# Softplus in a Mamba step: (1 + e) - 1 made by ScalarE, four terms summed by TensorE, no VectorE step between

## The diff under test

The VectorE instruction that made `sp_lost` from `a_ps` and `sp_exp` is gone. ScalarE writes 1 + e to SBUF (`sp_kept`) and not to PSUM, and after ln(1 + e) runs one more activation, in place, that takes 1 away again. TensorE adds four terms and not three: -sp_kept, +sp_exp, +sp_ln, +sp_relu. Its two waits, for VectorE and for ln(1 + e), become one, for `sp_kept`.

```diff
@@ scalar, iteration
                     act.wait_ge(S["sp_exp"], pr)
                     act.wait_ge(S["sp_relu"], pr)
-                    nc.scalar.activation(a_ps[:], sp_exp[:], ACT.Identity, bias=1.0).then_inc(S["sp_one"], 1)
+                    nc.scalar.activation(sp_kept[:], sp_exp[:], ACT.Identity, bias=1.0).then_inc(S["sp_one"], 1)
                     nc.scalar.activation(sp_ln[:], sp_exp[:], ACT.Ln, bias=1.0).then_inc(S["sp_ln"], 1)
+                    act.wait_ge(S["sp_one"], pr)
+                    nc.scalar.activation(sp_kept[:], sp_kept[:], ACT.Identity, bias=minus_one[:, 0:1]).then_inc(S["sp_kept"], 1)
                 if k.end:
                     for q in range(NF):
                         hidden_piece(k, q)
@@ vector, iteration
                 if k.fresh:
                     add_big(x_xn[:, a:b], x_m[:, a:b], x_q[:, a:b], "x", F)
-                if k.prep:
-
-                    dve.wait_ge(S["sp_one"], pr)
-                    nc.vector.scalar_tensor_tensor(sp_lost[:], a_ps[:], -1.0, sp_exp[:], ALU.add, ALU.subtract
-                                                   ).then_inc(S["sp_lost"], 1)
                 if k.fresh:
                     take_big(x_m[:, a:b], x_q[:, a:b], "x", F)
                 scan_state(k, 5, 1)
@@ tensor, iteration
-                    terms = ((sp_lost, minus_ident), (sp_ln, ident), (sp_relu, ident))
-                    pe.wait_ge(S["sp_lost"], pr)
-                    pe.wait_ge(S["sp_ln"], pr)
+                    terms = ((sp_kept, minus_ident), (sp_exp, ident), (sp_ln, ident), (sp_relu, ident))
+                    pe.wait_ge(S["sp_kept"], pr)
                     for term, sign in terms:
                         last = nc.tensor.matmul(a_ps[:].rearrange(flat), sign[:], term[:].rearrange(flat),
-                                                start=term is sp_lost, stop=term is sp_relu)
+                                                start=term is sp_kept, stop=term is sp_relu)
                     last.then_inc(S["dt_sum"], 1)
```

More of the change, by code:

```diff
@@ L132, in macaron_mamba_kernel @@
         nT = sb("nT", [P, TAPS - 1 + L])
-        sp_abs, sp_exp, sp_ln, sp_relu, sp_lost = (sb(f"sp_{n}", [P, NH, L]) for n in ("abs", "exp", "ln", "relu", "lost"))
+        sp_abs, sp_exp, sp_ln, sp_relu, sp_kept = (sb(f"sp_{n}", [P, NH, L]) for n in ("abs", "exp", "ln", "relu", "kept"))
         xc = [sb(f"xc{k}", [P, NH, L]) for k in range(2)]
@@ L166, in macaron_mamba_kernel @@
         p_bn p_stats p_var p_rstd p_neg p_shift p_norm n_trans n_evac z_ps conv_ps xc_ok zs_ok bc_ps bc_ok bc_out
-        dt_ps sp_abs sp_relu sp_exp sp_one sp_ln sp_lost dt_sum dt_ok dtx_ok
+        dt_ps sp_abs sp_relu sp_exp sp_one sp_ln sp_kept dt_sum dt_ok dtx_ok
         BC_in0 BC_in1 BC_in2 BC_in3 dA_ok dA_early dBx_ok scan_ok hC_ok y_acc y3_ok y3_trans y3_evac o_ps x2_ok
```

## What the kernel has to compute

```python
x = x + 0.5 * ffn(layernorm(x), w_gate, w_up, w_down)
x = x + mamba(layernorm(x), ...)
x = x + 0.5 * ffn(layernorm(x), w_gate, w_up, w_down)

# inside mamba, after the convolution and silu gave xc (256 tokens x 256 inner channels)
xp = xc @ x_proj_w.T
dt = softplus(xp[..., :1] @ dt_proj_w.T + dt_proj_b)
dA = exp(dt * A)                      # 16 states for each channel
dBx = dt * xc * B
h_t = dA_t * h_(t-1) + dBx_t;  y_t = sum over states of h_t * C_t
```

## Baseline

| what | value |
|---|---|
| time, median of 3 runs | 808.61 us (808.39 to 808.85) |
| the profiled execution: its own time, its span | 807.56 us, 805.8 us |
| VectorE busy | 719.3 us, 89% of the span |
| TensorE busy | 581.8 us, 72% |
| GpSimd busy | 564.2 us, 70% |
| ScalarE busy | 524.9 us, 65% |
| granted TensorE clock, mean | 0.852 |
| VectorE `sp_lost` (line 768) | 16 instructions, 11.0 us busy, 686 ns each |
| ScalarE `a_ps<-sp_exp`, the 1 + e (line 558) | 16 instructions, 9.7 us busy, 607 ns each |
| ScalarE `dt<-a_ps` (line 569) | 16 instructions, 9.4 us busy; 56.5 us idle before them, ended by the sum of line 1005 |

### Its profile

How to read it: one execution, slowest core, us unless ns; L and a number is a source line. 1 busy time by engine, 2 the same in 40 slices (tenths; PEclk the granted TensorE clock), 3 DMA queues, 4 the chain that set the end, 5 groups by cost and what they waited for, 6 DMA issues and landing times. The chain is left out here.

```text
span 805.8 us, 9317 instructions
## 1 busy us (share of the span) xinstructions
PE 581.8 (72%) x2903; PEld 444.9 (55%) x2903; DVE 719.3 (89%) x1031; ACT 524.9 (65%) x1159; POOL 564.2 (70%) x382
## 2 busy tenths in 40 slices
PE   2577777778676768586787777785878868766565
PEld 1254556656564657465665556574756646556443
DVE  7334989999999999999999999999999999989733
ACT  3545767677767666767767676768676667664443
POOL 4331869686868687877778687778787787767532
PEclk9968878889898979899898989798989989787766
DMA  3005142333231513233322315132233224330000
GB/s 82 1 7 184 56 144 99 118 100 119 87 131 55 170 53 123 101 107 118 105 68 89 135 54 168 54 118 100 107 112 107 76 79 146 112 118 15 7 7 20
DMA packets 30060, 73.54 MB, mean 91 GB/s; under 512 B 3291, under 2 KB 13628, under 8 KB 30012
## 3 DMA queue, kind: packets, MB, share of 16 engines
q1 hardware_dynamic: 29024, 72.53, 26.9%
q10 hardware_dynamic: 988, 0.43, 0.2%
HBM read 70.33 MB, written 2.62 MB: 91 GB/s over the span
## 5 line engine op out<-in xcount | busy, mean ns | idle before, releaser
L368 POOL TENSOR_TENSOR hC<-hs,BC 128x1024 f32<-128x1024 f32 x128 | 359.6, 2809 | 30.0 <-DVE hs L711 29.3
L711 DVE TENSOR_TENSOR_SCAN hs<-dA_ps,dBx 128x512 f32<-128x512 f32 x176 | 211.4, 1209 | 6.0 <-ACT dA_ps L463 5.7
L463 ACT ACTIVATE dA_ps<-dt,negA 128x255 f32<-128x255 f32 x352 | 151.8, 467 | 53.5 <-DVE hs L711 53.2
L878 PE MATMUL y_ps<-ident,hC 128*128 128x128 f32 x1024 | 146.2, 290 | 16.3 <-POOL hC L368 16.1
L691 DVE TENSOR_TENSOR dBx<-BC,dtx_ps 128x1024 f32<-128x1024 f32 x128 | 152.8, 1194 | 0.0
L878 PEld LDWEIGHTS y_ps<-ident,hC 128*128 128x128 f32 x1024 | 127.4, 151 | 30.2 <-POOL hC L368 20.7
L711 DVE TENSOR_TENSOR_SCAN hs<-dA_sb,dBx 128x512 f32<-128x512 f32 x80 | 110.0, 1407 | 0.0
L892 PE MATMUL f_ps<-wguT,xqT 128*128 128x352 f32 x64 | 35.8, 651 | 62.5 <-ACT xc L521 62.5
L360 POOL TENSOR_TENSOR x_xn<-x_q,x_sc 128x256 f32<-128x256 f32 (+1 forms) x22 | 18.2, 829 | 80.6 <-DVE x_q L617 80.6
L899 PE MATMUL f_ps<-ident,h_xn 128*128 128x128 f32 (+1 forms) x128 | 24.6, 303 | 63.8 <-ACT hqT L498 50.9
L920 PE MATMUL a_ps<-nT,inT 128*128 128x256 f32 x256 | 70.4, 437 | 0.0
(11 more groups left out here) (144 smaller groups left out, 1194.3 us busy)
## 6 DMA issues: line engine op xcount, KB each, us to landing
BC<-bc_rows SPq DMA_DIRECT2D x64, 1024.0 KB, 6.0
fx<-in_L_attn_x_dram SPq DMA_DIRECT2D x16, 128.0 KB, 2.1
out_dram<-yo SPq DMA_DIRECT2D x16, 128.0 KB, 1.9
bc_rows<-bc SPq DMA_DIRECT2D x16, 32.0 KB, 1.5
in_raw<-in_L_attn_in_proj_w_dram ACTq DMA_DIRECT2D x1, 256.0 KB
sg<-in_L_ffn_w_down_dram SPq DMA_DIRECT2D x1, 176.0 KB, 4.0
sg<-in_L_ffn_w_gate_dram SPq DMA_DIRECT2D x1, 128.0 KB, 3.6
sg<-in_L_ffn_w_up_dram SPq DMA_DIRECT2D x1, 128.0 KB, 3.9
```

The lines of the kernel that those rows point to most:

```text
L368: nc.gpsimd.tensor_tensor(hC[b][:], hs[b][:], C.unsqueeze(2).to_broadcast([P, CN, NH, L]), ALU.mult).then_inc(S["hC_ok"], 1)
L463: last = nc.scalar.activation(dst[:, hh, 1:L], dt[p][:, hh, 1:L], ACT.Exp, scale=negA[:, hh, s:s + 1])
L711: nc.vector.tensor_tensor_scan(hs[s][:, j].rearrange(flat), dA.rearrange(flat), dBx[c % 2][:, j].rearrange(flat), 0.0, ALU.mult, ALU.add). ...
L878: last = nc.tensor.matmul(y_ps[:, t, hh * P:(hh + 1) * P], hC[c % RING][:, j, hh, t * P:(t + 1) * P], ident[:], is_transpose=True, start=F ...
```

## On the chip

New time over old: 1.0297, so slower.

The changed kernel takes 831.53 us (median), the kernel before 808.5 us beside it: ratio 1.0297, 95% interval 1.0279 to 1.0314, 23 us slower. The profiled execution of after took 830.95 us, with a span of 829.2 us and a mean granted clock of 0.849 (0.852 before).

The account below looks back on a forecast made before the run. The bound was taken to be the chain from ScalarE's softplus to dt and dA, without slack. Removing VectorE's step gains nothing; 1.38 us more per sequence over 14 to 16 preparations, counted as 20.5 us, gives 829 us, range 821 to 834.

Parts of the forecast that it names:

- the VectorE step that goes is worth nothing: Ahead of VectorE's wait at chunk 7's first scan: removing 0.69 us, at most 11 us in all, only lengthens that wait.
- VectorE's own list set the period: Rival: TensorE and ScalarE chain has slack; about 0.5 us per removed instruction returns, 8 us, ending at 800.5; faster: chance 0.05.
- the additions lengthen the softplus chain: From softplus to dt: an activation ahead of hqT adds 0.52 us, a fourth TensorE term 0.86, together 1.38 per sequence.
- nothing returns it: Behind VectorE's wait: its work and ScalarE's waits for scans move equally; 19 to 22 us over 14 to 16 preparations, counted 20.5.

Follow-up runs that it names:

- ScalarE's activation alone: The kernel before with one more activation on ScalarE behind ln(1 + e), into a new tile that nobody reads: 814.17 us, ratio 1.0080.
- the fourth term alone on the chain: The changed kernel with the second activation moved behind ScalarE's copies of hqT: 811.36 us, ratio 1.0038 to the kernel before.

## Afterwards

### Why the time went where it was forecast, and why the sum was right only in part

**The main cause.** The change made the kernel 23 us slower for two reasons. Its two additions lie on a chain from ScalarE's softplus over the copies of hqT, TensorE's products and the sum to dt and to dA; and with the longer chain TensorE ran more of the work that others wait for at 1.2 GHz, down projections above all. The test was to fill an idle stretch of TensorE, the one that ends with the copy of hqT, with products that nobody reads. With the stretch filled in both, the changed kernel took 808.8 us and the kernel before 800.2 us: 8.6 us of the 23 stayed, and the other 14 us went. The filling gave the changed kernel 22.7 us and the kernel before 7 to 8. In the trace it took the long down projections away, those at the low clock: 6 of 10 full ones in the changed kernel, 1 in the kernel before, none in either with the stretch filled. (A full iteration is one with 24 products in its down projection.)

The profiled executions show where in the kernel the time went, in us:

| kernel | from the start to the dt copy of the first full iteration | from there to that of the tenth | the rest |
|---|---|---|---|
| before | 275.2 | 396.7 | 134.0 |
| changed | 283.9 | 410.1 | 135.2 |
| before, stretch filled | 271.2 | 396.6 | 130.3 |
| changed, stretch filled | 280.2 | 400.1 | 129.2 |

In the full iterations the change costs 13.4 us, and 3.5 us with the stretch filled; there the filling took 10 us from the changed kernel and nothing from the kernel before. Ahead of them it costs about 9 us without the filling and with it. But with another filling (three larger products into another tile) the changed kernel needed 274.1, 400.3 and 130.3 us for the three parts: the full iterations agree, the start does not, as it is only 2.9 us longer than that of the kernel before with the stretch filled. So of what stays with the stretch filled, some 3.5 us lie in the full iterations; the larger part, in the short first ones, is not settled. (The profiled execution of the changed kernel with the stretch filled took 811.3 us and was one of its slower ones.)

**Step: the VectorE step that goes is worth nothing, since VectorE waits for dA and dt anyway.** Right. The kernel before with only that step removed took 807.96 us, ratio 1.0006 (0.9995 to 1.0017); if VectorE's own list set the period, 8 us would have come back. The step that VectorE no longer does, 11.0 us in all, turned into longer waits: those for dA grew from 5.7 to 16.4 us.

**Step: the additions lengthen the softplus chain by 0.52 us on ScalarE and 0.86 us on TensorE, 1.38 us for each sequence.** Right in place, a little short in size. From 1 + e to the dt copy it is 10.90 us in the iterations of the changed kernel at full clock and 9.42 us before: 1.48 us. The fourth term takes 0.87 us of it. The activation takes 0.61 us from start to start, not 0.52: it was read off the neighbour, which has a constant in the instruction as its bias, while the new one reads its bias from a tile. The Trainium skill, on the page "ScalarE: Activation LUTs", section "What ACT_TABLE_LOAD costs", says that a bias read from a tile of one value for each partition adds about 93 ns to an activation. The trace agrees: 722 ns on average for the new activation (the second line), 635 ns for the one beside it (ScalarE's groups in after: busy, mean ns).

```profile
L558 ACT ACTIVATE sp_kept<-sp_exp 128x512 f32<-128x512 f32 x16 | 10.2, 635 | 0.0
...
L561 ACT ACTIVATE sp_kept<-sp_kept,minus_one 128x512 f32<-128x512 f32 x16 | 11.6, 722 | 0.0
```

**Step: nothing returns it, so 14 to 16 times 1.38 us, 20.5 us, is the loss.** Wrong. Where the down projections ran at full clock, most of it came back. With the stretch filled in both kernels the softplus chain is 10.90 us against 9.43, 1.47 us longer, but the period of most full iterations is 44.74 us against 44.40: only 0.34 us longer. The stretch from the dt copy to the next 1 + e is 1.13 us shorter (33.84 against 34.97 us). The forecast had taken everything behind the wait of VectorE as rigid. Two parts of it moved, and the second, which returned most, is again a matter of the clock:

- VectorE's rounding step h_q overlapped with GpSimd's product hC before, and no longer does. The lines are of the timelines of GpSimd and VectorE, first of before, then of after.

```profile
411.68 2.35 POOL L368 TENSOR_TENSOR hC<-hs,BC 128x1024 f32<-128x1024 f32 x1
```
```profile
413.45 2.07 DVE L613 SCALAR_TENSOR_TENSOR h_q<-h_m,h_xn 128x1408 f32<-128x1408 bf16 x1
```
```profile
422.57 2.37 POOL L368 TENSOR_TENSOR hC<-hs,BC 128x1024 f32<-128x1024 f32 x1
```
```profile
426.58 1.62 DVE L615 SCALAR_TENSOR_TENSOR h_q<-h_m,h_xn 128x1408 f32<-128x1408 bf16 x1
```

  Before, hC ends at 414.03, 0.58 us after h_q began, and h_q takes 2.07 us; after, hC is over at 424.94 when h_q begins, and h_q takes 1.62 us. VectorE now gives GpSimd its input earlier, ahead of its own longer wait: hC begins 0.95 us behind the start of the dt copy (421.62), and 3.19 us behind it before (408.49). That returns 0.45 us of that iteration; over the ten full iterations h_q went from 23.0 to 16.2 us. Between the two kernels with the stretch filled it is 1.85 against 1.62 us in such an iteration, 0.23 us returned. By the Trainium skill, page "SBUF — State Buffer", section "Who interferes with whom", a VectorE instruction with two inputs in SBUF contends with a GpSimd instruction that reads SBUF. Both inputs of h_q lie there, and these lengths agree with it.

- ScalarE's waits for the gate and up products, which cross the end of a stretch at the low clock, changed with where that stretch fell. The lines are of ScalarE's timeline, first of the kernel before, then of the changed kernel, both with TensorE's stretch filled: the second and third of three waits (the first is 2.17 us in both).

```profile
429.45 0.46 ACT L490 ACTIVATE sg<-g_ps 128x352 f32<-128x352 f32 x1 [1.54 <-PE u_ps L893]
...
430.79 0.46 ACT L490 ACTIVATE sg<-f_ps 128x352 f32<-128x352 f32 x1 [0.53 <-PE a_ps L893]
```
```profile
438.34 0.46 ACT L490 ACTIVATE sg<-g_ps 128x352 f32<-128x352 f32 x1 [0.76 <-PE u_ps L890]
...
439.52 0.46 ACT L490 ACTIVATE sg<-f_ps 128x352 f32<-128x352 f32 x1 [0.38 <-PE a_ps L890]
```

  The three waits sum to 4.24 us and to 3.31 us: 0.93 us returned. So the 0.34 us is not the price of the chain at an unchanged clock. With h_q's return alone an iteration would be 1.47 - 0.23 = 1.24 us longer, an estimate from these rows, and close to the forecast's 1.38 us. It can go the other way too. With only VectorE's step removed, h_q had become shorter as well (1.62 us, from 2.07), but the waits for the gate products grew from 4.04 to 4.44 us, and the period stayed at 44.41 us (44.44 before).

**Step that was missing: the clock.** The forecast used durations of TensorE at full clock and didn't ask whether the longer chain, with a longer idle stretch of TensorE on it (2.71 to 3.32 us), would keep it. In the changed kernel a full iteration with a long down projection takes 12.46 us from 1 + e to dt, 1.56 us more than one at full clock. And behind it ScalarE waits longer for the gate and up products. The lines are of ScalarE's timeline of the changed kernel, first behind a long down projection, then behind one at full clock.

```profile
398.22 0.46 ACT L490 ACTIVATE sg<-f_ps 128x352 f32<-128x352 f32 x1 [2.17 <-PE a_ps L890]
...
400.56 0.46 ACT L490 ACTIVATE sg<-g_ps 128x352 f32<-128x352 f32 x1 [1.54 <-PE u_ps L890]
...
402.03 0.46 ACT L490 ACTIVATE sg<-f_ps 128x352 f32<-128x352 f32 x1 [0.66 <-PE a_ps L890]
```
```profile
443.36 0.47 ACT L490 ACTIVATE sg<-f_ps 128x352 f32<-128x352 f32 x1 [1.53 <-PE a_ps L890]
...
445.60 0.46 ACT L490 ACTIVATE sg<-g_ps 128x352 f32<-128x352 f32 x1 [1.44 <-PE u_ps L890]
...
446.79 0.46 ACT L490 ACTIVATE sg<-f_ps 128x352 f32<-128x352 f32 x1 [0.38 <-PE a_ps L890]
```

The waits sum to 4.37 and 3.35 us, and the granted clock was 0.50 from 394.2 to 400.9 us in the first, from 441.95 to 445.3 us only in the second. So two successive periods of 46.3 and 45.8 us are 2.6 us longer than two of 44.74 us with the stretch filled: 1.56 us for the down projection and 1.02 us for the gate products. With the stretch filled the mean period falls from 46.00 to 44.86 us. By the Trainium skill, page "TensorE: Matmul & The Clock Gate", section "What's actually happening", the clock follows how busy TensorE has been lately. That filling the stretch with useless products took the long down projections away agrees with it (none is left in the kernel before, one short one in the changed kernel).

The two misses nearly cancel: 20.5 us for the chain, of which 8.6 us stay with the stretch filled, and nothing for the clock, where 14 us went with the filling. So it is by luck that the forecast of 829 us lies close to the measured 831.5.

**What stays open.** The parts don't add: ScalarE's activation alone cost 6.5 us, the fourth term alone on the chain 3.1, VectorE's step nothing, and all together 23. Each lengthens the chain by the expected amount, so the rest probably lies in where the low clock falls, but that was not shown. What brings a given down projection to the low clock wasn't isolated either: with the idle stretch at 2.7 us, as before, and the fourth term on the chain, four of ten were long. And the filling acts on the gate products and on the short first and last iterations as well, so 14 us is the price of the clock as this filling shows it, not of the full down projections alone. The changed kernel with the stretch filled also spread from 805.4 to 812.3 us over its ten runs, and with the other filling it took 806.1 us; why its short first iterations differ was not looked into.

### What to carry to other kernels

Before work is moved off the busiest engine, look at what ends that engine's idle time: if it waits once in each round of a loop for a chain over other engines, a step taken from it may be worth nothing, as here, and a step added to the chain counts. What a longer chain costs can't be summed from full-clock durations alone: look where TensorE stands idle on it, which products follow, and at what granted clock they ran. A few useless products in an idle stretch are a cheap experiment, and here also a gain: the kernel before went from 806.8 to 800.2 us by it.

### What the hardware showed that was not expected

- More work on TensorE made a kernel faster: six products of 0.43 us in each preparation with a down projection took the changed kernel from 831.5 to 808.8 us; the mean granted clock rose from 0.849 to 0.873.
- The mean clock told little: it was 0.852 before and 0.849 after, while the number of full down projections at the low clock went from 1 to 6. What counts is which work the low stretches fall on.
- A VectorE instruction became 0.45 us shorter (2.07 to 1.62 us) when an instruction of GpSimd no longer overlapped with it, after VectorE itself had lost a step elsewhere. With only that step removed it took 1.62 us too.
